# A graph attention kernel: PSUM banks dealt anew between spread scores and exchanged one-hots

### What is the reference?

```python
feats = jnp.einsum('nf,hfo->hno', x, W)
s_self = jnp.einsum('hno,ho->hn', feats, a_self)
s_neigh = jnp.einsum('hno,ho->hn', feats, a_neigh)
z = s_self[:, edge_row] + s_neigh[:, edge_col]
e = jnp.where(z > 0, z, LEAKY_ALPHA * z) * adj_val[None, :]
m = jax.ops.segment_max(e_h, edge_row, num_segments=N)
ex = jnp.exp(e_h - m[edge_row])
s = jax.ops.segment_sum(ex, edge_row, num_segments=N)
out = jax.ops.segment_sum((ex / s[edge_row])[:, None] * feat_h[edge_col], edge_row, num_segments=N)
```

### Which lines change?

The scores are spread over three banks in turn instead of two, so TensorE waits for the maximum of three chunks back. The exchange has one bank instead of two, so each set waits for the cast of the set before. The five sets are issued one each behind spreads 6 to 10, where before two were issued behind spread 6 and one each behind spreads 7 to 9; the own scores follow the last set, now behind spread 10.

```diff
-    pown, pedge, pOT, pbc, pagg = psum[0][:, 0:3 * NS], psum[0][:, 256:256 + 3 * NS], psum[2:4], psum[4:6], psum[7]
+    pown, pedge, pOT, pbc, pagg = psum[0][:, 0:3 * NS], psum[0][:, 256:256 + 3 * NS], psum[2], psum[3:6], psum[7]
+    DEEP = 3
...
-                dve.tensor_reduce(cmax[:, k, :], pbc[k % 2][:, :].rearrange("p (h e) -> p h e", h=HEADS),
+                dve.tensor_reduce(cmax[:, k, :], pbc[k % DEEP][:, :].rearrange("p (h e) -> p h e", h=HEADS),
...
-                         pOT[a % 2][:, 0:len(chunks) * P]).then_inc(S3["OT"], 1)
+                         pOT[:, 0:len(chunks) * P]).then_inc(S3["OT"], 1)
...
-                if a >= 2:
-                    pe.wait_ge(S3["OT"], kept(pe, before + (a - 1)))
+                if a >= 1:
+                    pe.wait_ge(S3["OT"], kept(pe, before + a))
...
-                    ins = pe.transpose(pOT[a % 2][:, c * P:(c + 1) * P], OH[:, n, k, :], ident[:, :])
+                    ins = pe.transpose(pOT[:, c * P:(c + 1) * P], OH[:, n, k, :], ident[:, :])
...
-                bank = pbc[k % 2]
-                if k >= 2 or not isinstance(first, int) or first:
-                    pe.wait_ge(S3["chunk_max"], kept(pe, first + (k - 1)))
+                bank = pbc[k % DEEP]
+                if k >= DEEP or not isinstance(first, int) or first:
+                    pe.wait_ge(S3["chunk_max"], kept(pe, first + (k - DEEP + 1)))
...
-                        if scores:
+                    if 6 <= k < 6 + len(OT_SETS) and scores:
+                        if k == 6:
                             pe.wait_ge(S3["onehot"][n2], uses(R, m + 2))
-                            for a in range(2):
-                                exchange(n2, sets, a)
-                    if k in (7, 8, 9) and scores:
-                        exchange(n2, sets, k - 5, (j, uses(R, m + RING)) if k == 9 else None)
-                    if k == 9 and scores:
+                        exchange(n2, sets, k - 6, (j, uses(R, m + RING)) if k == 10 else None)
+                    if k == 10 and scores:
                         own_scores(b, sets, done3)
```

### What does the profiler show before the change?

One profiled execution on the slowest core, in us unless ns is written; L12 is line 12 of the kernel. 1 busy time (PEld: TensorE's weight loads), 2 busy tenths in 40 slices (PEclk: granted clock), 3 DMA queues, 4 the chain that ended last, 5 costly groups with the idle time before them and its releaser, 6 DMA issues. The chain is left out here.

```text
span 3593.7 us, 57632 instructions
## 1 busy us (share of the span) xinstructions
PE 2676.3 (74%) x15797; PEld 2096.4 (58%) x15797; DVE 2399.1 (67%) x6562; ACT 1261.2 (35%) x4439; POOL 2590.6 (72%) x2719
## 2 busy tenths in 40 slices
PE   5578888888887856777666766647888888888887
PEld 3366666666666634555555555535666666666665
DVE  5578778787787833333333333327989998899987
ACT  4211111111111111111111111115777777777775
POOL 7777777777777747777777777747777777777771
PEclk8799999999999978888888888867999998899988
DMA  4344444444444425555555555534444444444441
GB/s 121 109 112 119 118 116 117 118 119 118 116 117 118 119 78 139 138 137 136 138 137 140 137 139 137 134 82 111 116 115 117 118 118 112 111 118 116 117 115 40
DMA packets 280884, 425.09 MB, mean 118 GB/s; under 512 B 116420, under 2 KB 198994, under 8 KB 280658
## 3 DMA queue, kind: packets, MB, share of 16 engines
q0 software_dynamic: 126560, 337.39, 36.2%
q1 hardware_dynamic: 108146, 52.91, 5.6%
q10 hardware_dynamic: 46080, 33.84, 2.9%
HBM read 372.96 MB, written 50.94 MB: 118 GB/s over the span
## 5 line engine op out<-in xcount | busy, mean ns | idle before, releaser
L799 POOL DMA_INDIRECT big<-msg,idx x1664 | 1580.0, 950 | 543.3 <-issue 489.9
L1095 PE MATMUL bank<-big,OH 128*128 128x257 f32 x3328 | 962.4, 435 | 291.2 <-DMA big<-msg,idx 291.2
L1285 POOL DMA_INDIRECT big<-msg,gidx x882 | 835.2, 947 | 341.1 <-issue 266.9
L1095 PEld LDWEIGHTS bank<-big,OH 128*128 128x128 f32 x3328 | 688.9, 217 | 422.5 <-DMA big<-msg,idx 301.0
L1408 DVE TENSOR_REDUCE cmax<-bank 128x4 f32<-128x512 f32 x882 | 604.6, 689 | 92.8 <-PE bank L1739 87.9
L1665 ACT ACTIVATE big<-big,pr 128x64 f32<-128x64 f32 x2684 | 651.2, 342 | 0.0
L1752 PE MATMUL bank<-big,OH 128*128 128x260 f32 x1764 | 587.6, 447 | 10.3 <-DVE big L1571 5.6
L1739 PE MATMUL bank<-mixedT,sel 108*128 108x128 bf16 x3528 | 371.0, 235 | 93.3 <-DVE cmax L1408 47.2
L1739 PEld LDWEIGHTS bank<-mixedT,sel 108*128 108x128 bf16 x3528 | 279.2, 105 | 229.1 <-DVE cmax L1408 84.7
L1752 PEld LDWEIGHTS bank<-big,OH 128*128 128x128 f32 x1764 | 330.1, 216 | 41.3 <-ACT big L1665 12.4
L1125 PEld LDWEIGHTS bank<-OH 128*98 128x98 f32 x1664 | 185.8, 167 | 147.0 <-DVE OH L962 87.1
(11 more groups left out here) (266 smaller groups left out, 3748.3 us busy)
## 6 DMA issues: line engine op xcount, KB each, us to landing
big<-msg,idx POOLq DMA_INDIRECT x1664
big<-msg,gidx POOLq DMA_INDIRECT x882
msg<-y ACTq DMA_DIRECT2D x64, 130.0 KB
msg<-y ACTq DMA_DIRECT2D x64, 128.0 KB
root<-y ACTq DMA_DIRECT2D x64, 128.0 KB
root<-root SPq DMA_DIRECT2D x64, 128.0 KB
xw<-in_x SPq DMA_DIRECT2D x64, 128.0 KB
x<-x1n ACTq DMA_DIRECT2D x64, 128.0 KB
```

The lines of the kernel that those rows point to most:

```text
L799: pool.indirect_dma_start(out=G[:, j, k, 0:D], out_offset=None, in_=msg[0:NODES, :], in_offset=bass.IndirectOffsetOnAxis(ap=idx[:, j, k:k ...
L1095: ins = pe.matmul(pagg[j][:, 0:D + 1], OH[:, j, k, :], G[:, j, k, 0:D + 1], start=(k == 0), stop=False)
L1285: pool.indirect_dma_start(out=G[:, j, k, 0:D + HEADS], out_offset=None, in_=msg3[0:NODES, :], in_offset=bass.IndirectOffsetOnAxis(ap=gidx[ ...
```

### What were the times without the change?

| | value |
|---|---|
| median of three runs | 3588.75 us |
| profiled execution, its own time | 3595.47 us |
| span of its trace | 3593.7 us |
| busy share of the span: PE, DVE, POOL, ACT | 74%, 67%, 72%, 35% |
| 2800 to 3200 us, busy: PE, DVE, ACT, POOL | 328.60, 362.63, 299.06, 291.22 us |
| 2800 to 3200 us, granted TensorE clock | 0.91 |
| spread maxima (L1408, DVE) | 882, 689 ns each |
| spread matmuls (L1739, PE) | 3528, 235 ns each |
| sets cast (L1653, ACT) | 245, 547 ns each |

### What was predicted before the run?

The attention step's chain of waits, with the exchange's tail on it, was taken to set the time. 1.6 - 0.7 = 0.9 us, less up to 0.2, about 0.8 us in 49 steps, some 40 us: 3628 us, range 3598 to 3652.

### Faster or slower?

Run time went up by 1.2%.

| | before | after |
|---|---|---|
| median of the runs on record | 3589.77 us (4 runs) | 3635.83 us (4 runs) |
| profiled execution, its own time | 3595.47 us | 3636.82 us |
| span of its trace | 3593.7 us | 3635.0 us |
| 2800 to 3200 us, busy: PE, DVE, ACT | 328.60, 362.63, 299.06 us | 319.19, 349.18, 293.93 us |
| 2800 to 3200 us, granted TensorE clock | 0.91 | 0.92 |

The ratio is 1.0123 with a 95% interval of 1.0098 to 1.0148: the change costs 46 us.

The account below looks back on a forecast made before the run.

Parts of the forecast that it names:

- a serial exchange on the loop that sets the step: Attention stage: the exchange's tail lies on the loop that sets the step; with one bank a set costs 1.3 us.
- The size of the exchange: Exchange: four turns of 1.3 us start the fifth set 1.6 us later, with scaling and own scores behind it.
- The gain from the third spread bank: Spreads: TensorE's 1.13 us wait ahead of the third spread goes; the run reaches the exchange up to 0.7 us earlier.
- VectorE itself gains little since it hardly waits: VectorE between one-hot and exponentials: it hardly waits there, so it gains little; no size given.
- 0.2 us off the work behind the own scores: Behind the own scores: spread 10 moves ahead of the last set, taking about 0.2 us from the work there.
- The rival: Spreads fill gaps between sets, later scaling is hidden, TensorE keeps half of 1.13 us: near 3561 us; faster by over 0.5%: 0.10.

### Why was the prediction nearly right?

**The main cause, a serial exchange on the loop that sets the step: right, and shown.** The exchange turns the one-hots of five sets of chunks: TensorE transposes a set into a PSUM bank and ScalarE casts it into SBUF. The forecast read from the chain of waits that the casts of the last set lead to the own scores, the sums and the last maximum, and so to the next step. With one bank the time from the first set to the scaling of gathered rows behind the last rose from 4.52 to 6.50 us a step. One exchange bank with two spread banks made the kernel 89 us slower than before (ratio 1.0264), and the whole change with only the second exchange bank put back took 3554.54 us where the change took 3635.83 us. The order of the sets is not the cause: alone it gave a ratio of 0.9952.

The Trainium skill's page "PSUM — Partial Sum Buffer" (PSUM bank collisions raise a hardware error) says that two engines must not work in the same bank and quadrant at once, and that the chip does not make one wait. No run here shows a collision; what the trace of the changed kernel shows is the wait that the program puts there, 0.45 to 0.54 us for the cast ahead of each set after the first. Each set would also write over the one that is being cast, so this kernel needs the wait in any case.

**The size of the exchange: too small.** The forecast put the fifth set 1.6 us later, by four turns of transposes and cast of 1.3 us each. Turns measured 1.31, 1.33, 1.39 and 1.43 us in one step, and the exchange grew by 1.98 us in the mean of all. Two things were missing. The turn was built from a cast at 0.54 us, its share of two back to back; a cast by itself takes 0.59 us. And the third cast stands behind the exponentials, so its turn, 1.39 us, is longer. What makes the fourth the longest stays open.

**The gain from the third spread bank: right at full clock, but not all of it.** The forecast had 0.7 us, one maximum's time. Take the way from the maximum that opens a step to the first set of the exchange. Among the steps with a granted TensorE clock of 1.00 on all of this way, it fell from 7.95 us (28 steps) to 7.23 us (40 steps), 0.72 us. The mean over all steps fell by 1.20 us. The rest is in the steps whose clock fell on this way: 17 of 45 before, at 9.50 us, and 4 of 44 after, at 8.37 us. With three spread banks alone such steps took 8.40 us (15 of 45), some 1.1 us less than with two. The windows of the kernel before show a long step (3078.9 us on) and a normal one, the same work from the end of the one-hots on (length, busy us of each engine with counts, granted TensorE clock, DMA share, GB/s):

```profile
core 0: us, PE busy (x) PEld busy (x) DVE busy (x) ACT busy (x) POOL busy (x), PEclk, DMA share, GB/s
3078.90:3085.70 6.80, 6.80 (x53) 5.21 (x52) 5.28 (x17) 2.63 (x12) 4.33 (x5) 0.62 0.51 132
2913.00:2918.00 5.00, 3.87 (x46) 2.88 (x45) 4.90 (x17) 2.65 (x12) 3.78 (x5) 1.00 0.49 133
```

**"VectorE itself gains little since it hardly waits": wrong in the steps whose clock fell.** In the long one TensorE is busy all the time at a mean clock of 0.62 and VectorE for 5.28 of 6.80 us. The timeline of the kernel before shows VectorE waiting there for spreads of 0.64 us, which take 0.39 us elsewhere:

```profile
3081.80 0.63 PE L1739 MATMUL bank<-mixedT,sel 108*128 108x128 bf16 x4
...
3082.47 0.69 DVE L1408 TENSOR_REDUCE cmax<-bank 128x4 f32<-128x512 f32 x1 [0.54 <-PE bank L1739]
...
3083.20 0.64 PE L1739 MATMUL bank<-mixedT,sel 108*128 108x128 bf16 x4
...
3083.88 0.69 DVE L1408 TENSOR_REDUCE cmax<-bank 128x4 f32<-128x512 f32 x1 [0.57 <-PE bank L1739]
```

Three spread banks alone made the kernel 41 us faster (ratio 0.9889), more than the forecast's 0.7 us in 48 steps, 34 us, and it stopped there at GpSimd's gathers, 18 of 1.25 us in a step of 22.43 us.

**0.2 us off the work behind the own scores, because spread 10 moves ahead: seen only where the clock fell.** The piece from the scaling of rows to the next maximum grew by 0.21 us in the changed kernel, and fell by 0.51 us with the new order alone. At a granted clock of 1.00 it takes 9.53 us before (19 steps) and 9.52 us with the new order alone (39 steps): the move takes nothing off it. Where the clock fell in it, it takes 10.64 us before and 10.40 us after. What moved the mean is how many steps have the fall there: 26 of 45 before, 7 of 46 with the new order alone, 43 of 44 after. The windows of the kernel after show the exchange and the stretch behind it:

```profile
core 0: us, PE busy (x) PEld busy (x) DVE busy (x) ACT busy (x) POOL busy (x), PEclk, DMA share, GB/s
2916.90:2923.40 6.50, 4.12 (x42) 3.12 (x38) 6.46 (x21) 3.15 (x9) 4.72 (x5) 1.00 0.39 109
2923.40:2927.00 3.60, 3.41 (x31) 2.84 (x32) 2.24 (x7) 3.60 (x16) 2.84 (x3) 0.58 0.42 111
```

TensorE was busy for 4.12 of 6.50 us in the serial exchange at full clock, and then the granted clock fell to a mean of 0.58, between its levels of 1.2 and 2.4 GHz, while the sums ran. So the place of the loss moved: fewer slow spreads ahead of the exchange, more slow sums behind it. What moved it stays open. The gaps of the serial exchange do not do it alone: with one exchange bank and two spread banks the clock fell behind the exchange in 20 of 42 steps, no more often than before.

**The sum.** Forecast 1.6 - 0.7 - up to 0.2, some 0.8 us a step and 40 us; measured 1.98 - 1.20 + 0.21, 0.98 us a step and 46 us. Both large terms were too small, by 0.4 and 0.5 us, and the errors cancelled: that the number came so near is luck, the sign and the path are not. The rival, that spreads fill the gaps and the scaling is hidden, would have left the kernel near 3561 us; the spreads did stand in the gaps, but TensorE still waited 0.45 us in each turn.

### What carries over to other kernels?

When a buffer is taken from one pair of engines and given to another, price both in their own stretch: a loop of two engines over a single bank costs the sum of their turns and the hand-overs between them, here 1.33 us for transposes of 0.66 us and a cast of 0.59 us, and not the longer of the two. Look for tiles that live in different parts of a step before trading: here the transposed scores could share an exchange bank, and then the third spread bank made the kernel 1.1% faster, where the trade of banks made it 1.2% slower. See what comes next before summing gains, too: GpSimd's 18 gathers of 1.25 us capped this one at 22.4 us a step.

### What did the runs show of the hardware?

Moving VectorE's small operands from PSUM to SBUF alone cost 2.4%, though the VectorE operations that read them were not longer: the one-hot took 2.55 us on average with either. What grew were gathers that GpSimd issued beside them, 3.21 us where others took 0.95 us, and 1.10 us on average instead of 0.95 us. The Trainium skill's page "SBUF — State Buffer" (Who interferes with whom) says that a VectorE instruction with two SBUF inputs contends with a GpSimd instruction that reads SBUF. The trace agrees, with 0.95 us grown to 3.21 us beside a one-hot of 2.54 us. From 2600 to 3400 us 59 gathers took over 1.2 us, where none did before the move. Of these, 32 lie beside a one-hot and 24 beside VectorE's scaling of gathered rows (1.22 us), which after the move reads both inputs from SBUF too.

TensorE's granted clock fell within steps, and the schedule changed where: on the way to the exchange in 17 of 45 steps before and 4 of 44 after, behind the exchange in 26 of 45 before and 43 of 44 after. A fall behind the exchange took a piece of 9.53 us to 10.64 us in the kernel before, one ahead of it a piece of 7.95 us to 9.50 us. The mean clock over 2800 to 3200 us hardly differs (0.91 and 0.92), so the mean does not show where the fall hurts.
